# A vision-transformer block with eight experts: TensorE's expert tiles without a loop, the first expert's rows gathered by products

**Profile.** One profiled execution on the slowest core, in us unless ns is written; L12 is line 12 of the kernel. 1 busy time (PEld: TensorE's weight loads), 2 busy tenths in 40 slices (PEclk: granted clock), 3 DMA queues, 4 the chain that ended last, 5 costly groups with the idle time before them and its releaser, 6 DMA issues.

```text
span 176.3 us, 3157 instructions
## 1 busy us (share of the span) xinstructions
PE 146.1 (83%) x1112; PEld 133.7 (76%) x1113; DVE 67.4 (38%) x249; ACT 59.1 (34%) x119; POOL 42.5 (24%) x47
## 2 busy tenths in 40 slices
PE   6998999899999995007999998919999999999810
PEld 1876698899999764006999997819999999999700
DVE  1068756476898778601011313012312131312110
ACT  1122373553484635200251605104334251613000
POOL 7003110000106237710000513302414060506051
PEclk9999999999999998555799999999999999999995
DMA  5999996000102121340046799982897869822213
GB/s 169 391 367 396 380 382 205 0 4 2 33 0 93 33 93 52 109 121 19 0 114 216 224 327 254 285 219 85 245 330 206 220 218 306 244 34 29 27 17 44
DMA packets 19272, 28.63 MB, mean 162 GB/s; under 512 B 2127, under 2 KB 14100, under 8 KB 19252
## 3 DMA queue, kind: packets, MB, share of 16 engines
q1 hardware_dynamic: 15860, 24.43, 41.8%
q0 software_dynamic: 2528, 3.12, 9.9%
q10 hardware_dynamic: 864, 0.79, 1.3%
HBM read 22.43 MB, written 5.91 MB: 161 GB/s over the span
## 4 chain that ended last, share of the span: by engine, by line
PE 46%; issue 4%; DMA 3%; POOL 1%; POOLq 1%; DVE 1%; ACT 0%
PE ps L1120 22%; PE ps L1137 21%; PE ps L1152 2%; PE ps L1083 2%; DMA x_sb<-rows 2%; DMA rows<-xr,slot 1%; POOLq L158 1%; POOL out L479 1%; POOL rows L454 1%; DVE yT L847 0%; DVE x_T L833 0%; ACT hidT L597 0%; DVE y_sb L851 0%; POOLq L335 0%; POOLq L489 0%
## 5 line engine op out<-in xcount | busy, mean ns | idle before, releaser
L1120 PE MATMUL ps<-x_T,wi_sb 128*128 128x192 f32 (+2 forms) x256 | 40.2, 314 | 4.4 <-issue 3.6
L1120 PEld LDWEIGHTS ps<-x_T,wi_sb 128*128 128x128 f32 x256 | 38.0, 199 | 5.2 <-issue 5.2
L479 POOL DMA_INDIRECT out<-y_sb,to x16 | 23.4, 1461 | 73.7 <-DVE y_sb L851 64.7
L597 ACT ACTIVATE hidT<-ps 128x448 f32<-128x448 f32 x32 | 17.4, 543 | 63.8 <-PE ps L1120 63.8
L1137 PE MATMUL ps<-hidT,w_sb 128*128 128x192 f32 (+2 forms) x256 | 37.1, 303 | 1.3 <-ACT hidT L597 0.8
L1137 PEld LDWEIGHTS ps<-hidT,w_sb 128*128 128x128 f32 x256 | 35.4, 191 | 2.0 <-ACT hidT L597 1.0
L847 DVE COPY yT<-ps 128x448 f32<-128x448 f32 x8 | 5.0, 625 | 33.2 <-PE ps L1137 33.2
L445 POOL TENSOR_TENSOR root<-var,half 128x1 f32<-128x1 f32 (+1 forms) x10 | 5.7, 570 | 41.9 <-DVE var L643 41.7
L833 DVE COPY x_T<-ps 128x448 f32<-128x448 f32 x8 | 5.0, 625 | 24.8 <-PE ps L1083 24.8
L851 DVE TENSOR_SCALAR y_sb<-ps,row_gate 112x256 f32<-112x256 f32 x16 | 7.0, 479 | 18.5 <-PE ps L1152 18.5
L884 PE MATMUL ps<-w_tok_sb,patches_sb 128*128 128x256 f32 (+1 forms) x60 | 14.0, 382 | 0.0
(11 more groups left out here) (118 smaller groups left out, 167.6 us busy)
## 6 DMA issues: line engine op xcount, KB each, us to landing
wi_sb<-in_wi SPq DMA_DIRECT2D x8, 1024.0 KB, 7.0
w_sb<-in_w SPq DMA_DIRECT2D x8, 1024.0 KB, 7.1
rows<-spare SPq DMA_DIRECT2D x1, 1904.0 KB, 9.7
x_sb<-rows SPq DMA_DIRECT2D x8, 238.0 KB, 5.4
patches_sb<-in_patches SPq DMA_DIRECT2D x6, 296.0 KB, 4.8
w_tok_sb<-in_w_tok ACTq DMA_DIRECT2D x6, 128.0 KB, 5.4
out<-h SPq DMA_DIRECT2D x4, 128.0 KB, 1.7
wq_sb<-in_wq SPq DMA_DIRECT2D x1, 256.0 KB, 5.4
```

Of the source, the lines that this page charges most:

```text
L479: pool.indirect_dma_start(out=out, out_offset=bass.IndirectOffsetOnAxis(ap=to[:, i, r:r + 1], axis=0), in_=y_sb[:, i, r, :], in_offset=Non ...
L597: act.activation(hidT[:, 2 * q:2 * q + 2, :], ps[:, UP + q, 0:2 * CAP].rearrange("p (k n) -> p k n", k=2), ACT.Gelu_apprx_tanh).then_inc(h ...
L1120: mm = pe.matmul(dst[:, :, 0:n], wi_sb[:, i, m, f * P:(f + 1) * P], x_T[:, m, :].rearrange("p (r n) -> p r n", r=2)[:, :, 0:n], start=(m = ...
```

**Starting point.**

| | before |
|---|---|
| time, median of 3 (lowest to highest) | 179.45 us (177.75 to 180.24) |
| the profiled execution's own time, and its span | 178.26 us, 176.3 us |
| TensorE busy (share of the span) | 146.1 us (83%) |
| VectorE, ScalarE, GpSimd busy | 67.4, 59.1, 42.5 us |
| granted TensorE clock, mean over the span | 0.938 |
| granted clock from 80 to 85 us, 85 to 90, 90 to 95 | 0.50, 0.87, 1.00 |
| GpSimd's power (line 445), mean of ten | 570 ns |
| packets of instructions on queue q8: 80 to 120 us, 120 to 150 | 8, none |

**Reference program.**

```python
tokens = jnp.einsum('bnp,dp->bnd', patches, W) + b        # + cls row, + positions -> h
h = h + attention(layernorm(h), wq, wk, wv, wo)           # 16 heads of 16, 4 key heads, causal
xg = layernorm(h).reshape(8, 74, 256)
probs = softmax(xg @ w_router)                            # 8 experts
_gate, idx = top_k(probs, 2)
# each row goes to its two experts, with probs as its weight
e_h = gelu(einsum('gech,ehf->gecf', expert_in, wi))       # 256 -> 1024
out = einsum('gech,gtec->gth', einsum('gecf,efh->gech', e_h, wo), combine)
h = h + out
```

**Patch.** TensorE's tiles 0 to 7 are emitted one after the other in place of the loop. For the first expert, VectorE builds a 0/1 matrix `pick` for each chunk out of the ranks, and TensorE multiplies the normalised rows with it (stage D), so that the transposed rows arise in PSUM without the memory; ScalarE and VectorE copy one half each. All experts, the first too, are still scattered and loaded, since the first tile's targets and gates are read from there. GpSimd does all small operations of both norms, not the power alone. One table of places becomes one for each engine, and the count of rows (C) and the ranking of two chunks have PSUM places of their own.

```diff
-    (7, "b"): [("R", 2), ("W", 4), ("X", 3), ("M", 3), ("X", 4), ("K", 2), ("M", 4), ("R", 3), ("R", 4),
-               ("K", 3), ("K", 4)],
+    (7, "a"): [("W", 3), ("K", 2)],
+    (7, "b"): [("X", 3), ("W", 4), ("R", 3), ("D", 0), ("X", 4), ("D", 1), ("R", 4), ("K", 3), ("D", 2),
+               ("K", 4), ("C", 4), ("D", 3), ("D", 4)],
...
 # GpSimd
                 pool.wait_ge(wanted, c + 1)
-                pool.tensor_tensor(root[0:n, c:c + 1], var[0:n, c, 0:1], half[0:n, :], ALU.pow).then_inc(ready, 1)
+                pool.tensor_scalar(var[0:n, c, 0:1], mv[0:n, c, 1:2], EPS, None, ALU.add)
+                chain(pool.tensor_scalar(var[0:n, c, 1:2], mv[0:n, c, 1:2], EPS, -0.5, ALU.add, ALU.mult))
+                chain(pool.tensor_tensor(root[0:n, col], var[0:n, c, 0:1], half[0:n, :], ALU.pow))
+                chain(pool.tensor_scalar(newton[0:n, col], root[0:n, col], var[0:n, c, 1:2], root[0:n, col],
+                                         ALU.mult, ALU.mult))
+                pool.tensor_scalar(rstd[0:n, col], newton[0:n, col], 1.5, root[0:n, col],
+                                   ALU.add, ALU.mult).then_inc(ready, 1)
+            def shift_of(c):
...
+                root_of(c, stats2_ready, root2_ready)
+                pool.wait_ge(root2_ready, c + 1)
+                pool.tensor_scalar(shift_n[0:n, c:c + 1], mv[0:n, c, 0:1], rstd[0:n, c:c + 1], -1.0,
+                                   ALU.mult, ALU.mult).then_inc(norm_ready, 1)
...
-            root_of(1, stats2_ready, root2_ready)
+            shift_of(1)
+            shift_of(2)
             scatter(1)
-            root_of(2, stats2_ready, root2_ready)
-            root_of(3, stats2_ready, root2_ready)
-            root_of(4, stats2_ready, root2_ready)
+            shift_of(3)
+            shift_of(4)
             scatter(2)
             scatter(3)
             scatter(4)
...
 # ScalarE
+            act.wait_ge(xT_done, 1)
+            act.activation(x_T[:, 0, :], ps[:, DOWN, 0:CAP], ACT.Copy).then_inc(half_copied, 1)
...
 # VectorE
+                    if stage == "O":
+                        dve.wait_ge(rank_done, c + 1)
+                        dve.wait_ge(step, own_at[c])
+                        dve.tensor_scalar(pick[0:n, c, :], cst[0:n, C_ORDER:C_ORDER + CAP],
+                                          ps[0:n, RANK_BANK[c], 16:17], own[0:n, col],
+                                          ALU.is_equal, ALU.mult).then_inc(pick_ready, 1)
...
+            dve.wait_ge(xT_done, 1)
+            dve.tensor_copy(x_T[:, 1, :], ps[:, DOWN + 1, 0:CAP]).then_inc(xT_ready, 1)
+            extra(NG, "a")
...
-            rows_T(0)
             tile(0, 0)
...
 # TensorE
+                    if stage == "D":
+                        if c == 0:
+                            pe.wait_ge(pT_ready, 2 * NG)
+                        pe.wait_ge(xn2_ready, 2 * c + 1)
+                        pe.wait_ge(pick_ready, c + 1)
+                        for k in range(KD):
+                            mm = pe.matmul(ps[:, DOWN + k, 0:CAP], xr[0:n, c, 0, k * P:(k + 1) * P], pick[0:n, c, :],
+                                           start=(c == 0), stop=(c == NC - 1))
                         if c == NC - 1:
...
+                            mm.then_inc(xT_done, 1)
...
             def tile(t, i, k, k_next, sized):
-                rows_T(t + 1, 1 - i, k_next)
+                first = isinstance(t, int) and t == 0
+                if not first:
+                    rows_T(t + 1, 1 - i, k_next)
                 w = width(t) if sized else None
                 down(t, i, k, w)
+                if first:
+                    pe.wait_ge(place_ready, NC)
+                    rows_T(t + 1, 1 - i, k_next)
                 w = width(t + 1) if sized else None
                 up(t + 1, 1 - i, k_next, w, t)
...
                 tile(first, 0, first // 2, first // 2, sized)
+                if sized:
+                    for t in range(first + 1, end - 1):
+                        tile(t, t % 2, t // 2, (t + 1) // 2, sized)
+                    return
                 with pe.Fori(first // 2 + 1, end // 2) as k:
                     tile(2 * k - 1, 1, k - 1, k, sized)
                     tile(2 * k, 0, k, k, sized)
...
             pe.wait_ge(width_ready, 1)
-            start(0, 0, 0, width(0))
+            pe.wait_ge(half_copied, 1)
+            up(0, 0, 0, width(0))
             tiles(0, E, True)
```

More of the change, by code:

```diff
@@ L75 @@
 DW = D + 16
-EXTRA = {
-    (2, "a"): [("W", 0), ("M", 0)],
+RANK_BANK = [7, 7, 2, 6, 7]
+COUNT_BANK = 3
+PE_EXTRA = {
+    (2, "a"): [("W", 0)],
     (3, "a"): [("X", 0)],
@@ L83 @@
     (4, "a"): [("K", 0)],
-    (4, "b"): [("W", 1), ("M", 1)],
+    (4, "b"): [("W", 1)],
     (5, "a"): [("X", 1)],
     (5, "b"): [("R", 1)],
-    (6, "a"): [("K", 1), ("W", 2), ("M", 2)],
-    (6, "b"): [("X", 2)],
-    (7, "a"): [("W", 3)],
-    (7, "b"): [("R", 2), ("W", 4), ("X", 3), ("M", 3), ("X", 4), ("K", 2), ("M", 4), ("R", 3), ("R", 4),
-               ("K", 3), ("K", 4)],
+    (6, "first"): [("W", 2)],
+    (6, "a"): [("K", 1)],
+    (6, "mid"): [("X", 2)],
+    (6, "b"): [("R", 2)],
+    (7, "a"): [("W", 3), ("K", 2)],
+    (7, "b"): [("X", 3), ("W", 4), ("R", 3), ("D", 0), ("X", 4), ("D", 1), ("R", 4), ("K", 3), ("D", 2),
+               ("K", 4), ("C", 4), ("D", 3), ("D", 4)],
+}
+ACT_EXTRA = {
+    (3, "a"): [("X", 0)],
+    (3, "b"): [("R", 0)],
+    (5, "a"): [("X", 1)],
+    (5, "b"): [("R", 1)],
+    (6, "b"): [("X", 2)],
+    (7, "a"): [("R", 2)],
+    (7, "b"): [("X", 3), ("X", 4), ("R", 3), ("R", 4)],
+}
+DVE_EXTRA = {
[11 rows of a table added]
 }
@@ L106 @@
 C_WIDTH = C_TILE + OVER
-C_END = C_WIDTH + len(WIDTHS) - 1
+C_ORDER = C_WIDTH + len(WIDTHS) - 1
+C_END = C_ORDER + CAP
 def constants():
@@ L121, in constants @@
     c[:, C_EXPERT:C_EXPERT + E] = np.arange(E)[None]
-    c[:, C_BASE:C_BASE + E] = np.arange(E)[None] * EROWS
+    c[:, C_BASE:C_BASE + E] = np.arange(E)[None] * (EROWS / P)
     c[:, C_LIMIT:C_LIMIT + BLOCKS - 1] = np.arange(1, BLOCKS)[None] * CAP
     c[:, C_TILE:C_TILE + OVER] = np.arange(OVER)[None]
-    c[:, C_WIDTH:C_END] = WIDTHS[:-1]
+    c[:, C_WIDTH:C_ORDER] = WIDTHS[:-1]
+    c[:, C_ORDER:C_END] = 2 * (np.arange(CAP) % CR) + np.arange(CAP) // CR
     return c
@@ L215, in vit_block @@
         best_at = sb("best_at", [P, NC, 8], U32)
-        neg_top = sb("neg_top", [P, NC])
+        below = sb("below", [P, NC, 8])
         ex = sb("ex", [P, NC, 8])
@@ L220, in vit_block @@
         both = sb("both", [P, NC, E], BF16)
-        base_bf = sb("base_bf", [1, E], BF16)
+        base_bf = sb("base_bf", [P, E], BF16)
+        own = sb("own", [P, NC])
+        pick = sb("pick", [P, NC, CAP])
         place_k = sb("place_k", [P, NC, TOPK, E])
@@ L306, in vit_block @@
         rank_done = sem("rank_done")
+        count_done = sem("count_done")
+        pick_ready = sem("pick_ready")
+        half_copied = sem("half_copied")
         place_ready = sem("place_ready")
@@ L443, in root_of @@
                 n = rows_of(c)
+                col = slice(c, c + 1)
                 pool.wait_ge(wanted, c + 1)
-                pool.tensor_tensor(root[0:n, c:c + 1], var[0:n, c, 0:1], half[0:n, :], ALU.pow).then_inc(ready, 1)
+                pool.tensor_scalar(var[0:n, c, 0:1], mv[0:n, c, 1:2], EPS, None, ALU.add)
[6 more added lines that the diff above has]
+            def shift_of(c):
+                n = rows_of(c)
+                root_of(c, stats2_ready, root2_ready)
+                pool.wait_ge(root2_ready, c + 1)
+                pool.tensor_scalar(shift_n[0:n, c:c + 1], mv[0:n, c, 0:1], rstd[0:n, c:c + 1], -1.0,
+                                   ALU.mult, ALU.mult).then_inc(norm_ready, 1)
+                pool.wait_ge(norm_ready, c + 1)
             def scatter(c):
                 n = rows_of(c)
-                pool.wait_ge(xn2_ready, c + 1)
+                pool.wait_ge(xn2_ready, 2 * c + 2)
                 pool.wait_ge(gate_ready, c + 1)
@@ L459, in _ @@
                 root_of(c, stats_ready, root_ready)
-            root_of(0, stats2_ready, root2_ready)
+            shift_of(0)
             pool.wait_ge(rows_ready, 16 + 1)
             scatter(0)
-            root_of(1, stats2_ready, root2_ready)
+            shift_of(1)
+            shift_of(2)
             scatter(1)
-            root_of(2, stats2_ready, root2_ready)
-            root_of(3, stats2_ready, root2_ready)
-            root_of(4, stats2_ready, root2_ready)
+            shift_of(3)
+            shift_of(4)
             scatter(2)
@@ L548, in extra @@
             def extra(i, at):
-                for stage, c in EXTRA.get((i, at), ()):
+                for stage, c in ACT_EXTRA.get((i, at), ()):
                     n = rows_of(c)
@@ L557, in extra @@
                     if stage == "R":
+                        act.wait_ge(norm_ready, c + 1)
+                        act.activation(xr[0:n, c, 0, 0:D], h[0:n, c, :], ACT.Identity, bias=shift_n[0:n, c:c + 1],
```

(78 more changed lines are left out.)

**Outcome.** Run time went up by 2.8%.

| | before | changed |
|---|---|---|
| time, median of 4 (lowest to highest) | 179.84 us (177.75 to 182.61) | 184.51 us (182.44 to 185.83) |
| the profiled execution's own time, and its span | 178.26 us, 176.3 us | 185.83 us, 184.0 us |
| TensorE, VectorE, ScalarE, GpSimd busy | 146.1, 67.4, 59.1, 42.5 us | 154.7, 64.8, 60.8, 54.5 us |
| granted TensorE clock, mean over the span | 0.938 | 0.941 |

The ratio of the times is 1.028, interval 1.020 to 1.036: the change made the kernel slower. The profiled execution of the changed kernel is the longest of its four, so what is read from it is held against the profiles of the experiments.

The account below looks back on a forecast made before the run. TensorE was taken to bound the kernel once the experts start; 179.45 - 9.5 gained by the second tile + 3 to 6 for written-out code, with a little kept from skipped transposes, gave 173.5 us, range 167 to 181.

Parts of the forecast that it names:

- the code that the loop had spared: TensorE's written-out tiles 3 to 7, all first passes: nine further products were to lose 3 to 6 us.
- the old first pass's 4 us: Loop's first pass before the change: about 4 us lost over six products, including a 3.60 us pause with nothing to wait for.
- The rival that the forecast named: Narrow variants jump beyond fetched code; six or more products pause 3.6 us each, giving 190 us; slower by over 2%: 0.20.
- the gain up to the second tile's up product: Second tile's up product, still needing scatter and load, was to start near 85.5 us against 94.94: 9.5 us gained.
- the forecast's own sum: Whole kernel: 179.45 - 9.5 + 3 to 6 us, with a little kept from the skipped transposes: 173.5 us.
- half a microsecond: First-stage norms moved to GpSimd: they may add half a microsecond.
- a first up product at about 73.5 us: First expert, fed by ten gathering products: up product at about 73.5 us instead of 81.57, done by 79.
- the wait for the first rows: Before the experts, TensorE stands 9.5 us for rows scattered and loaded back; gathering products costing about 3 us replace it.

**Why the prediction was wrong.**

The forecast was 173.5 us and faster; measured was 184.51 and slower.

**The main cause is the written-out tiles.** From the second tile's up product to the end they took 83.7 us in the changed kernel and 73.1 before. With only the loop put back, this stage took 73.1 us again and the kernel 175.5 us, 9 less than the changed one and 2.9% faster than the kernel before. Written out in the kernel before and nothing else, the tiles cost less: the stage took 4.4 us longer and the kernel 1.4% (184.25 us against 180.31 by the medians). Why they cost more in the changed kernel isn't shown, beyond pauses that were longer there.

**What pauses TensorE is a long jump into code that is run for the first time.** Each product exists in four variants, and TensorE jumps over those it doesn't need. In the changed kernel the pauses of 4.67, 0.91 and 4.00 us stood before tiles 3, 5 and 6, where four variants lie between the one just run and the next. With the variants in the opposite order five lie before tiles 4 and 7 and two before tiles 3, 5 and 6: the pauses left 3, 5 and 6 and stood before 4 and 7, with 4.76 and 2.71 us. In the loop the jumps before tiles 5 and 6 cost nothing, in passes that go over the loop's code a second and third time, and no instruction packet moved there from 120 to 150 us. With each tile's variant fixed in the program, and so no jump at all, the same stage took 68.5 us and the kernel 169.4 us.

The length of a jump is not the whole rule. Four variants lie before tile 1 too, and it did not pause in the kernel before or with the tiles alone written out; tile 5 paused in one of three written-out kernels in the old order, by 0.91 us. The jumps over four that paused long stood behind down products of 4.15 to 4.66 us, those before tiles 1 and 5 behind down products of 5.2 to 5.4. Whether it is this time, the number of branches taken on the way (one more before tiles 3 and 6 than before 1 and 5) or the place of the code that decides wasn't tried.

The nine packets more of the written-out kernel (24 for 15, 16 KB each, for four tiles more) make about 37 KB for a tile and 4.6 KB for a variant, an estimate: four variants are some 18 KB, more than a packet, and three some 14 KB, less than one. The Trainium skill, page "Runtime: NRT & Kernel Launch", section "Instruction fetch mechanics", says that instructions come in blocks of 16 KB fetched in sequence, and that a taken branch whose target lies outside the current window waits for a fetch. The packets' size agrees (0.39 MB in 24), and the moved pauses fit the wait; how far the window reaches no run here shows. The same section says that kernels therefore prefer to be fully unrolled. Here that held only without the branches: written out with them the tiles lost to the loop, written out with the variants fixed they took 68.5 us against its 73.1.

**A pause can cost twice.** After pauses of 4.67 and 4.76 us the granted clock was 0.58 and 0.50, and half an up product that takes 1.78 us at full clock took 3.49; one of 2.60 took 5.46. It is not so after every pause: behind one of 3.33 us the same half took 2.02.

**The step that failed.** The forecast priced the code that the loop had spared, nine further first-run products by its count (it is eight), at 3 to 6 us, by spreading the old first pass's 4 us evenly over its products. That pass had nearly all its loss in one place, the jump over four variants into a narrow product (3.60 us). The written-out tiles cost 10.6 us in the profiled run, 7.0 with the variants in the opposite order, 6.5 with the first norm repaired and 4.4 alone. So the price fits only the last of these. Counting the jumps over four among the tiles ahead would have given one or two more of 3.6 us, 3.6 to 7, and the slower clock behind them on top. The rival that the forecast named, slower because narrow variants jump beyond fetched code, had the mechanism; it counted six or more such pauses, and there were two long ones, one of them in the kernel before already. The other term that failed is the gain up to the second tile's up product, 2.7 us where 9.5 were forecast; the next two points say where it went. It explains 6.8 of the 12.3 us by which the profiled run missed the forecast, the tiles 4.6 to 7.6. The point of 173.5 us also lay at the lower end of the forecast's own sum, 172.95 to 175.95.

**GpSimd's norms were mis-sized too.** The forecast gave the first norm half a microsecond. GpSimd needs 2.0 us for a chunk, five operations in a chain, and TensorE's first transposes wait for it: 6.94 us in place of 4.50 to the keys' projection, 2.4 us lost. About half of that is the wait itself (1.61 us for 0.44); the rest is the lower clock behind it, 3.46 us for a product of 1.89. With these operations back on VectorE it was 4.50 again and the kernel took 180.0 us.

**The gather gave less than forecast, but it worked.** Forecast was a first up product at about 73.5 us and 9.5 us gained at the second tile. It started at 78.8, and the second tile 2.7 us earlier than before. The time from the last ranking to the first up product did shrink, from 12.3 to 4.3 us. Of these 8 us, 2.4 went into the first norm, 1.85 into the rebuilt tail of attention (the ranking came that much later, counted from the keys' projection; the forecast had allowed 2 us for that), and 1 us into a later start of the first transposes, which varies by more than that between kernels. Which operation of the tail costs the 1.85 was not tried. Of the 4.3 us that are left, 1.55 are a pause before the first up product; with the variants fixed in the program it was 0.14. The forecast also had the first up product done within 5.5 us; it took 7.12, and between 5.44 and 8.06 in the other kernels with the gather, so this gain doesn't come every time.

**Right was** that the gather takes the wait for the first rows off the path, and that the loop's first pass was the place to look. With the loop and the first norm put back together, the rest of the change took 173.36 us. That it is close to the forecast time is luck: two costs that the forecast had priced too low are left out there, and what is left gains some 6 us where 9.5 were forecast.

**What to carry to other kernels.**

Before a loop with branches is written out, look whether its first pass pauses with nothing to wait for and its later passes don't: then the loop is what spares the later passes the fetch, and each written-out copy pays the first pass again. Don't average such a pause over the code; find which jump it stands behind and count the jumps of that kind; the count is an upper bound, since here two of the four jumps of the same length hardly paused or not at all. And moving a chain of tiny operations to a free engine is a gain only if nobody waits for the chain's end: price the chain from first to last, with the gaps, where its result is next needed.

**What the runs showed that was not expected.**

- The place of a pause follows the order in which variants are laid out: turning it round took away 4.67 and 4.00 us at tiles 3 and 6 and put 4.76 and 2.71 us at tiles 4 and 7, at nearly the same total time (184.51 and 184.11 us).
- The same jump's pause varies: before tile 3 it was 4.67 us, 4.03 with the first norm repaired, 3.33 with the tiles alone written out, and in the loop's first pass 3.60 in the kernel before and 1.68 with the gather. Whether the load on the DMA queues sets its length stays open; it wasn't tried.
- With the choices of variants fixed in the program, the tile stage was 68.5 us, 4.6 less than in the loop, which still pays for its first pass.
